# Centring by TensorE, a reciprocal on ScalarE and seven spread transfers in a convolution-attention-experts kernel

**Trace summary.** The page is one execution under the profiler, slowest core; times in us unless marked ns, Lnnn a source line. Parts: engine busy times, 40 slices in busy tenths (PEclk is TensorE's granted clock), DMA queues, the critical chain, the costliest instruction groups (busy, mean ns, idle before and its releaser), DMA issues. The chain is left out here.

```text
span 6938.2 us, 130381 instructions
## 1 busy us (share of the span) xinstructions
PE 6357.1 (92%) x50102; PEld 2418.2 (35%) x50102; DVE 5095.7 (73%) x9427; ACT 4241.3 (61%) x9488; POOL 4828.9 (70%) x3347
## 2 busy tenths in 40 slices
PE   5999999999999999999999999999999997999999
PEld 1333333333333333333333333333333333444443
DVE  5877777777777777777777777777777772666665
ACT  2566666666666666666666666666666664666665
POOL 2777777777777777777777777778788785223332
PEclk8999999999999999999999999999999998999999
DMA  2111111111111111111111111111111102333443
GB/s 38 22 36 36 36 36 36 36 36 36 36 36 36 27 36 36 32 35 36 36 36 36 36 36 36 36 33 33 30 33 31 35 22 60 103 105 104 107 106 93
DMA packets 300489, 312.50 MB, mean 45 GB/s; under 512 B 218216, under 2 KB 275952, under 8 KB 295776
## 3 DMA queue, kind: packets, MB, share of 16 engines
q1 hardware_dynamic: 282976, 252.78, 15.2%
q0 software_dynamic: 16896, 51.40, 3.7%
HBM read 162.23 MB, written 77.18 MB: 35 GB/s over the span
## 5 line engine op out<-in xcount | busy, mean ns | idle before, releaser
L556 DVE TENSOR_REDUCE part_max<-bank 128x1 f32<-128x448 f32 x5600 | 3155.2, 611 | 738.9 <-PE bank L756 728.1
L710 ACT ACTIVATE probs<-bank 128x392 f32<-128x392 f32 x6400 | 2725.7, 501 | 1428.3 <-PE bank L763 1416.4
L756 PE MATMUL bank<-ks,qs 96*128 96x448 f16 x5600 | 2037.1, 364 | 401.3 <-DMA ks<-parts 273.9
L466 POOL TENSOR_TENSOR psum<-probs 128x784 f32<-128x784 f32 x1024 | 1915.4, 1871 | 635.3 <-ACT probs L710 618.8
L469 POOL TENSOR_TENSOR psum<-psum,probs 128x784 f32<-128x784 f32 x1024 | 1917.8, 1873 | 149.5 <-POOL psum L466 2.2
L763 PE MATMUL bank<-qs,ks 98*128 98x392 f16 x6400 | 1940.9, 334 | 49.4 <-ACT probs L710 39.8
L775 PE MATMUL bank<-probs,vs 128*32 128x392 f32 x12288 | 1623.3, 517 | 7.1 <-DVE psum L616 5.0
L777 PE MATMUL bank<-psum,ones 128*32 128x392 f32 x4096 | 1609.6, 517 | 0.0
L756 PEld LDWEIGHTS bank<-ks,qs 96*128 96x128 f16 x5600 | 545.8, 97 | 1566.4 <-DVE part_max L556 827.8
L763 PEld LDWEIGHTS bank<-qs,ks 98*128 98x128 f16 x6400 | 618.2, 98 | 858.2 <-ACT probs L710 538.9
L1085 ACT ACTIVATE h<-l_bank,xin 128x392 f32<-128x392 f32 x1024 | 637.9, 673 | 416.2 <-PE l_bank L1179 416.2
(11 more groups left out here) (147 smaller groups left out, 5276.9 us busy)
## 6 DMA issues: line engine op xcount, KB each, us to landing
xin<-in_x_dram SPq DMA_DIRECT2D x64, 784.0 KB, 8.6
xs<-x_dram SPq DMA_DIRECT2D x512, 98.0 KB, 2.5
xpk<-in_x_dram SPq DMA_DIRECT2D x64, 392.0 KB, 12.8
feat<-xn POOLq DMA_DIRECT2D x32, 784.0 KB, 6.2
t_dram<-t SPq DMA_DIRECT2D x32, 784.0 KB, 3.4
x_dram<-xn SPq DMA_DIRECT2D x32, 784.0 KB, 5.0
res<-t_dram SPq DMA_DIRECT2D x256, 98.0 KB, 2.6
out_dram<-fin POOLq DMA_DIRECT2D x256, 98.0 KB, 2.8
```

The source lines that it names most:

```text
L466: gp.tensor_tensor(into, one, two, ALU.add).then_inc(sum_part, 1)
L556: v.tensor_reduce(part_max[:, b, m:m + 1], m_bank[place.bank()][:, 0:MW], AX.X, ALU.max).then_inc(m_used, 1)
L710: s.activation(probs[:, held(c, k), :], s_bank[n % 3][:, 0:2 * QW], ACT.Exp, scale=scale).then_inc(p_ready, 1)
L756: mm(m_bank[place.bank()][:, 0:MW], qs[par][0:KS, b * P:(b + 1) * P], ks[par][0:KS, m * MW:(m + 1) * MW], start=True, stop=True).then_inc( ...
```

**Old kernel.**

| | before |
| --- | --- |
| median of three runs | 6934.01 us |
| profiled execution, time | 6940.09 us |
| its span | 6938.2 us |
| TensorE busy | 6357.1 us (92%) |
| VectorE busy | 5095.7 us (73%) |
| ScalarE busy | 4241.3 us (61%) |
| GpSimd busy | 4828.9 us (70%) |
| idle of TensorE before L756, all of it | 401.3 us |
| of it ended by the transfer `ks<-parts` | 273.9 us |

**Task.**

```python
x = x + conv3x3(group_norm(x), sign(weight))
t = to_tokens(x)                       # (32, 3136, 64)
n = layernorm(t)                       # over the 64 features
Q, K, V = n @ W_q, n @ W_k, n @ W_v    # 32 features each
w = softmax(Q @ K.T / sqrt(32))        # 3136 x 3136 for each image
t = t + (w @ V) @ W_o + b_o + n
t = t + experts(layernorm(t))          # 8 experts, gates from the mean over images
```

**Modification.** Three parts of the computation take another form, and the order is set anew. The layer norms' mean matmul takes the matrix `centre = ident - block` in place of `block`, so that PSUM holds the centred values; ScalarE squares them from there and copies them out, and VectorE subtracts nothing. The reciprocal of the softmax denominator is exp(-ln) on ScalarE in place of two halves on VectorE. The row sums of the rest block come by a matmul with `ones_rest` (ones in 64 rows, zeros in the others) in the fourth column tile, in place of an addition on VectorE. The spread has 7 transfers in place of 9: the parts are stored by chunk and half, the high keys and the low remainder are next to each other, the queries go in 3 transfers and the keys in 4. The places of the order change, and the row-maximum matmuls are spread over it by the work of TensorE and VectorE in each interval, no longer evenly.

```diff
-PARTS = 9
+PARTS = 7
-DVE_LAG = 0
+DVE_LAG = 0.06
-VISIT_AT, DOOR = 0, 1
-SUM_LAG, APPLY_LAG, REST_LAG = 2.7, 2.81, 10.88
+VISIT_AT, DOOR = 0.13, 1
+SUM_LAG, APPLY_LAG, REST_LAG = 3.01, 2.05, 0.7
-PREPARE_AT = (0.39, 2.59, 5.85, 7.59, 11.39, 13.86, 17.16, 25.86, 29.36, 32.79, 36.09, 40.12)
+PREPARE_AT = (1.65, 5.68, 7.39, 10.01, 13.79, 15.48, 17.59, 27.42, 30.81, 34.37, 37.44, 41.12)
-PROJ_AT, SPREAD_AFTER = 6.12, 5.89
-VALUES_AT = (50.8, 58.67)
-BORDER, LAST_MAX = 58.0, -5.16
-ROW_AFTER = (1.2, 2.2, 3.02, 3.46)
+PROJ_AT, SPREAD_AFTER = 4.69, 1.85
+VALUES_AT = (47.28, 57.77)
+BORDER, LAST_MAX = 56.34, 0.52
+ROW_AFTER = (0.96, 1.94, 3.2, 3.46)
...
+WORK = {"score": (0.0, 0.165), "value": (0.0, 0.66 * TURN + 0.22), "project": (0.0, 0.85), "divide": (0.33, 0.0),
+        "stats": (0.53, 0.0), "moments": (0.8, 0.0), "pair": (0.5, 0.25), "shift": (0.2, 0.0), "conv": (0.48, 2.0), "mean": (0.0, 0.66),
+        "var": (0.0, 0.66), "proj": (0.48, 0.5), "values": (1.8, 1.0)}
+MAX_WORK, BALANCE = (0.53, 0.19), 0.6
...
+    loads = []
     for a, b in spans:
-        share = round(count * (b - first) / (last - first)) - len(places)
+        there = [WORK.get(kind, (0.0, 0.0)) for at, _, kind, _ in order if a <= at < b]
+        loads.append([sum(w[e] for w in there) for e in range(2)])
+    rate = (sum(w[0] for w in loads) + count * MAX_WORK[0]) / (sum(w[1] for w in loads) + count * MAX_WORK[1])
+    even = [count * (b - a) / (last - first) for a, b in spans]
+    shares = [(rate * w[1] - w[0]) / (MAX_WORK[0] - rate * MAX_WORK[1]) for w in loads]
+    shares = [max(BALANCE * m + (1 - BALANCE) * n, 0.0) for m, n in zip(shares, even)]
+    shares = [m * count / sum(shares) for m in shares]
+    places, total = [], 0.0
+    for (a, b), m in zip(spans, shares):
+        total += m
+        share = round(total) - len(places)
...
-        parts = sb("parts", [P, 2, HALF], F16)
+        parts = sb("parts", [P, QC, 2, QW], F16)
...
-                        q_hi, k_hi, q_lo, k_lo = (slice(j * U, (j + 1) * U) for j in range(4))
-                        for j, part in enumerate((q_hi, q_lo, q_hi)):
-                            for h in range(2):
-                                sp.dma_start(by_chunk(qs[par], slice(j * U, (j + 1) * U))[:, h], parts[part, h, :].rearrange("p (c i) -> p c i", i=QW)).then_inc(qk_ready, 16)
-                        for j, part in enumerate((k_hi, k_hi, k_lo)):
-                            sp.dma_start(ks[par][j * U:(j + 1) * U, 0:S], parts[part].rearrange("p h n -> p (h n)")).then_inc(qk_ready, 16)
+                        q_lo, k_both, k_hi, q_hi = slice(0, U), slice(U, 3 * U), slice(2 * U, 3 * U), slice(3 * U, P)
+                        for j, part in enumerate((q_hi, q_hi, q_lo)):
+                            sp.dma_start(qs[par][j * U:(j + 1) * U, 0:S], parts[part].rearrange("u c h i -> u (c h i)")).then_inc(qk_ready, 16)
+                        for to, part in ((slice(0, 2 * U), k_both), (slice(2 * U, KS), k_hi)):
+                            for h in range(2):
+                                sp.dma_start(ks[par][to, h * HALF:(h + 1) * HALF].rearrange("u (c i) -> u c i", i=QW), parts[part, :, h, :]).then_inc(qk_ready, 16)
...
+                v.tensor_tensor(centre[:], ident[:], block[:], ALU.subtract)
...
-                        elif kind == "mean":
-                            q, = a
-                            dve.wait_ge(mean_done, im.count(CH, q + 1))
-                            v.tensor_tensor(piece(xn, q), piece(tres, q), xb[:, 0:CW], ALU.subtract).then_inc(x_used, 1)
...
-                    elif kind == "rest":
-                        c, = a
-                        rest, at = slice(0, S - BLOCKS * P), ((c + 1) * TURNS_OF - 1) % (SUMS // TURN) * TURN + TURN - 1
-                        dve.wait_ge(p_ready, im.count(QC * KB, (c + 1) * KB))
-                        dve.wait_ge(sum_ready, im.count(QC * TURNS_OF, (c + 1) * TURNS_OF))
-                        v.tensor_tensor(psum[rest, at, :], psum[rest, at, :], probs[rest, HELD, :], ALU.add).then_inc(rest_ready, 1)
...
-                        if n < 2:
-                            half = slice(n * QW // 2, (n + 1) * QW // 2)
-                            v.reciprocal(rden[:, half], xb[:, QW + half.start:QW + half.stop]).then_inc(divided, 1)
-                            return
...
-                            act.wait_ge(x_used, place.x(place.x_use + 1))
-                            s.activation(sq[:, q % 2, :], piece(xn, q), ACT.Square).then_inc(sq_ready, 1)
+                            act.wait_ge(mean_done, im.count(CH, q + 1))
+                            s.activation(sq[:, q % 2, :], xb[:, 0:CW], ACT.Square).then_inc(sq_ready, 1)
+                            s.activation(piece(xn, q), xb[:, 0:CW], ACT.Copy).then_inc(x_used, 1)
...
+                    elif kind == "den":
+                        c, = a
+                        den = rden[:]
+                        act.wait_ge(proj_done, im.count(QC, c + 1))
+                        s.activation(den, xb[:, QW:2 * QW], ACT.Ln).then_inc(den_ready, 1)
+                        act.wait_ge(den_ready, im.count(2 * QC, 2 * c + 1))
+                        s.activation(den, den, ACT.Exp, scale=-1.0).then_inc(den_ready, 1)
...
-                            mm(o_bank[GROUP * U:P, 0:2 * QW], ones[:], psum[:, (c * ROUNDS + r) % SUMS, :], start=r == 0, stop=r + 1 == ROUNDS)
+                            mm(o_bank[GROUP * U:P, 0:2 * QW], ones[:], psum[:, (c * ROUNDS + r) % SUMS, :], start=r == 0, stop=False)
                         if TURN * g + TURN == ROUNDS:
+                            pe.wait_ge(p_ready, im.count(QC * KB, (c + 1) * KB))
+                            mm(o_bank[GROUP * U:P, 0:2 * QW], ones_rest[:], probs[:, HELD, :], start=False, stop=True)
...
-                            mm(xb[:, 0:CW], block[:], piece(t2[:, par, :], q), start=True, stop=True).then_inc(mean2_done, 1)
+                            mm(xb[:, 0:CW], centre[:], piece(t2[:, par, :], q), start=True, stop=True).then_inc(mean2_done, 1)
...
-                        mm(xb[:, 0:CW], block[:], piece(tres, q), start=True, stop=True).then_inc(mean_done, 1)
+                        mm(xb[:, 0:CW], centre[:], piece(tres, q), start=True, stop=True).then_inc(mean_done, 1)
```

More of the change, by code:

```diff
@@ L74 @@
 THIRD = 2 * (-(-QW // GROUP))
-DVE_LAG = 0
+DVE_LAG = 0.06
 VALUE_AFTER = HELD - VISIT
-VISIT_AT, DOOR = 0, 1
-SUM_LAG, APPLY_LAG, REST_LAG = 2.7, 2.81, 10.88
-GATHER_AFTER, PROJECT_AFTER, DIVIDE_AFTER, DIVIDE_STEP = -0.19, 2.75, 0.1, 0.73
-STATS_AT, STATS_STEP, PAD_AT, PAD_STEP = 75.86, 2.15, 117.81, 18.09
-PREPARE_AT = (0.39, 2.59, 5.85, 7.59, 11.39, 13.86, 17.16, 25.86, 29.36, 32.79, 36.09, 40.12)
-NORMS_AT = (73.7, 76.5, 79.78, 83.31, 85.67, 88.75, 98.15, 105.7)
-PROJ_AT, SPREAD_AFTER = 6.12, 5.89
-VALUES_AT = (50.8, 58.67)
-BORDER, LAST_MAX = 58.0, -5.16
-ROW_AFTER = (1.2, 2.2, 3.02, 3.46)
-FETCH_AT, STORE_AT = 52.59, 125.04
+VISIT_AT, DOOR = 0.13, 1
+SUM_LAG, APPLY_LAG, REST_LAG = 3.01, 2.05, 0.7
+GATHER_AFTER, PROJECT_AFTER, DEN_AFTER, DIVIDE_AFTER, DIVIDE_STEP = 0.35, 2.81, 0.96, 2.2, 1.0
+STATS_AT, STATS_STEP, PAD_AT, PAD_STEP = 75.86, 2.7, 118.84, 17.71
+PREPARE_AT = (1.65, 5.68, 7.39, 10.01, 13.79, 15.48, 17.59, 27.42, 30.81, 34.37, 37.44, 41.12)
+NORMS_AT = (73.7, 77.39, 80.61, 83.14, 85.52, 88.63, 98.33, 105.76)
+PROJ_AT, SPREAD_AFTER = 4.69, 1.85
+VALUES_AT = (47.28, 57.77)
+BORDER, LAST_MAX = 56.34, 0.52
+ROW_AFTER = (0.96, 1.94, 3.2, 3.46)
+FETCH_AT, STORE_AT = 53.27, 142.64
 def visit_at(n):
@@ L99, in beside_visit, with max_places @@
     return -int((edge - at) // VISIT) * VISIT + edge + 0.03
-def max_places(first, last, count):
+WORK = {"score": (0.0, 0.165), "value": (0.0, 0.66 * TURN + 0.22), "project": (0.0, 0.85), "divide": (0.33, 0.0),
+        "stats": (0.53, 0.0), "moments": (0.8, 0.0), "pair": (0.5, 0.25), "shift": (0.2, 0.0), "conv": (0.48, 2.0), "mean": (0.0, 0.66),
+        "var": (0.0, 0.66), "proj": (0.48, 0.5), "values": (1.8, 1.0)}
+MAX_WORK, BALANCE = (0.53, 0.19), 0.6
+def max_places(order, first, last, count):
     edge = (VALUE_AFTER + VISIT_AT) % VISIT
@@ L107, in max_places @@
     spans = list(zip(marks, marks[1:]))
-    places = []
+    loads = []
     for a, b in spans:
-        share = round(count * (b - first) / (last - first)) - len(places)
+        there = [WORK.get(kind, (0.0, 0.0)) for at, _, kind, _ in order if a <= at < b]
[9 more added lines that the diff above has]
+        share = round(total) - len(places)
         early = max(share - DOOR, 0)
@@ L124, in timeline @@
         order.append((c * BLOCKS + BLOCKS - 0.3, "attend", "score", (c, BLOCKS)))
-        order.append((c * BLOCKS + BLOCKS + REST_LAG, "attend", "rest", (c,)))
         for g in range(ROUNDS // TURN):
@@ L135, in timeline @@
         order.append((at, stage, "project", (c,)))
-        order += [(at + DIVIDE_AFTER + DIVIDE_STEP * n + lag, stage, "divide", (c, n)) for n in range(4)]
+        order.append((at + DEN_AFTER, stage, "den", (c,)))
```

(56 more changed lines are left out.)

**Forecast.** The prediction took TensorE as the engine the others wait for, its large idle stretch being the wait for spread operands. Its terms summed to 6.5 us less an image, 208 us over 32 images, giving 6726 us, range 6630 to 6870.

**After the run.** Run time went down by 5.9%.

The kernel after takes 6528.17 us (median of four runs, 6523.01 to 6536.22) against 6936.08 us for the kernel before on the same chip: a ratio of 0.9413, 95% interval 0.9397 to 0.9429, or 407.9 us less. The forecast was 6726 us, 6630 to 6870: the direction was right, the gain twice as large as forecast.

The account below looks back on a forecast made before the run.

Parts of the forecast that it names:

- the term for the clock: Slow TensorE matmuls after the wait for spread operands: estimated 2 us an image, of which 1.5 us would go.
- the waits on VectorE: VectorE loses row-sum addition, reciprocals and centring, which shortens buffer waits by perhaps 1 us an image.
- The wait for the spread: TensorE's wait before the next image's first row-maximum matmul, 8.8 us an image: about 6 us goes, 2 to 3 remain.
- The added ones matmul: Rest-block ones matmul on TensorE, eight times 0.518 us an image: half shows beside three short ones, 2 us more.
- The slower case of the forecast: Row transfers still before the spread, wait whole, extra matmul showing in full (133 us): 7067 us; chance of slower 0.06.

**Why the direction was right and the size was not.**

The main cause is the wait of TensorE for the next image's spread operands, and the low clock beside it. In the kernel before, the spread transfers stood on SyncE's queue behind eight row-maximum transfers and were issued 5.94 us after their data were ready; TensorE idled 8.8 us an image. In the kernel after, the spread is issued 0.03 us after its data, and the wait is 1.5 us. With these two groups of transfers swapped on that queue and nothing else, the kernel took 6740.7 us against 6933.3 us: 193 us of the 408. With the whole new order and the old forms it took 6672.8 us (261 us less), with the new forms alone 6919.1 us (15 us less).

The forecast had this mechanism right. The step that failed is the term for the clock: it counted 1.5 us an image for the slow matmuls after the one long wait, and 4.3 us went, since the clock also fell a second time in most slots, away from that wait. That is 2.8 us of the 6.9 us an image by which the forecast fell short. About 3 us more of the gain stay unplaced, and the waits on VectorE were put too low (1 us forecast; 4.2 us went and 1.8 us of new waits came).

On the queue, the Trainium skill says in "DMA: Bandwidth & Descriptors", section "Anatomy of one DMA — SWDGE (gpsimd) path", that the DMA engines do not wait on semaphores and that such a wait is made by the issuing sequencer before dispatch. The section is about transfers that GpSimd issues; on SyncE's queue the trace agrees: in one slot of the kernel before SyncE stood until the row maxima were written at 3061.68 us, then took 4.88 us for the eight row transfers, and the spread, ready at 3060.71 us, stood behind them.

Point by point, per image, where the forecast had 6.5 us less and 13.4 us (177.6 to 164.2 us a slot) were measured:

- **The wait for the spread: about 6 us less.** Right in cause, a little small: 7.3 us less. Its parts were 1.3 us for two transfers fewer and 4.9 us for the row transfers, less 1.3 us for an earlier first use; these make 4.9 us and leave a wait of 3.9 us, so that the 6 us, with 2 to 3 us left, did not come out of them and are in part luck. The row transfers held the spread for 5.9 us, not 4.9: to the 4.9 us of issuing comes 1.0 us in which the queue waited for the row maxima. Seven transfers in place of nine shortened the issuing by 0.83 us (6.22 to 5.39 us), not 1.3 us.
- **The clock: 1.5 us less.** This is the term that was mis-sized most. The forecast read one stretch around the wait (granted clock 0.80) and counted 2 us, of which 1.5 us would go. Over 3000 us of steady work the granted clock was 0.96 before and 1.00 after. Before, TensorE was busy at the lower level for 5.4 us an image behind the wait and for 3.3 us at a second fall, where no transfer was waited for (granted clock 0.66 from 3186 to 3191 us, behind small waits on VectorE); after, for 0.2 us. At half the clock that is 2.7 + 1.7 - 0.1 = 4.3 us, an estimate from these rows. The Trainium skill, "TensorE: Matmul & The Clock Gate", section "What's actually happening", says that the clock is gated by how busy TensorE has lately been; the rows agree, 0.50 behind the 8.6 us wait and 1.00 in the same part of a slot in the kernel after. The second fall is gone with the new order and the old forms too; which of its places did that was not tested.
- **Waits on VectorE: perhaps 1 us less.** Too small: 4.2 us an image went, while 1.8 us of new waits came on the remainder, on the attention output and on ScalarE's probabilities.
- **The added ones matmul: 2 us more, since half of it would show.** Too small, in the other direction: 3.6 us more. The forecast counted one matmul of 0.518 us a chunk; the trace has two for each such matmul of the program, one 0.33 us behind the other (128 in an image where the program has 64, and two here). The next lines show how far the last short matmuls of a chunk are from TensorE's next work, before and after.

The timeline of the kernel before at the end of a chunk (start us, us, engine, line):

```profile
1100.32 0.40 PE L781 MATMUL bank<-probs,vs 128*32 128x132 f32 x6
1100.65 0.36 PE L756 MATMUL bank<-ks,qs 96*128 96x448 f16 x1
```

and that of the kernel after:

```profile
3010.43 0.29 PE L786 MATMUL bank<-probs,vs 128*32 128x132 f32 x3
3010.45 0.49 PE L783 MATMUL bank<-probs,ones_rest 128*32 128x392 f32 x1
3010.55 0.28 PE L786 MATMUL bank<-probs,vs 128*32 128x132 f32 x3
3010.78 0.49 PE L783 MATMUL bank<-probs,ones_rest 128*32 128x392 f32 x1
3011.21 0.36 PE L762 MATMUL bank<-ks,qs 96*128 96x448 f16 x1
```

From the first short matmul to the next work it was 0.33 us and is 0.78 us, and it is so in every chunk of the steady stretch at full clock (0.327 and 0.774 us in the mean): 0.45 us a chunk, 3.6 us an image. Two ones matmuls at 0.33 us apart are 0.66 us, so about two thirds of the price shows and not half: the short ones beside them (at most 132 columns against 392) hide the rest at most. The slower case of the forecast, 133 us for the matmul in full, had the same miscount.

These terms sum to 7.3 + 4.3 + 4.2 - 1.8 - 3.6 = 10.4 us of the 13.4. The other 3.0 us are nearly all working time and not waiting: TensorE's idle time fell by 10.0 us an image, and 9.7 us of that are the waits above; its busy time fell by 3.4 us (162.9 to 159.5 us), where the clock and the ones matmul account for 0.7 us. What made the rest of the work shorter stays open.

What the forecast did not price at all is where the row-maximum matmuls stand. With them spread evenly, the kernel after took 6691.0 us, 163 us more: the last full group of row maxima of the image in attention came later, its transfers held the spread back by 1.93 us again, the wait rose to 4.0 us, and TensorE was busy at the lower clock level for 5.1 us an image. The forecast's strongest way to a slower kernel, the row transfers still standing before the spread, was thus the right thing to fear; the new placement is what kept them clear.

The parts do not simply add. The new forms were worth 15 us by themselves and nothing measurable with the queue swapped (ratio 0.9711 against 0.9712), but 71 us on top of the new order (6672.8 to 6601.8 us, both with nine transfers). TensorE waited longer on ScalarE's probabilities with the forms at the old places (2.3 against 1.1 us an image) and at the new ones too (1.7 against 0.9 us), so this wait does not tell the two apart; which of the new places makes the forms pay was not settled. The seven transfers were worth 74 us in the kernel after (6601.8 us with nine): 0.9 us an image of wait, 28 us in 32 images, and 2.6 us an image less work at the lower clock level, about 42 us in 32 images.

**What to carry to other kernels.**

A long wait on a transfer may be a matter of the order on its queue: compare when the data were ready with when the transfer was issued, and look what the queue issued, or waited for, in between. Price the low clock over whole periods and not after one wait, and count only the time in which TensorE works at the lower level: what it idles there is already in the wait. Count the matmuls of a new form in the trace of an old one like it, not in the program. When work moves off one engine, expect it to pay only where the order of the others lets the freed time through; test order and work apart.

**What the runs showed of the hardware that was not expected.**

A difference of under a microsecond in a wait went along with a lower clock: with a mean wait of 2.3 us an image (nine transfers) TensorE worked 2.8 us an image at the lower level, with 1.5 us (seven) 0.2 us, and the two kernels differ by 74 us where the wait alone explains 28 us. The mean wait does not settle it by itself: the new order with the old forms also waited 2.3 us, and worked 1.6 us at the lower level. And a 32-column float32 ones matmul in the free column tile ran as two matmuls 0.33 us apart and added 0.45 us a chunk, so that the shorter matmuls beside it (at most 132 columns against 392) hid no more than a third of its 0.66 us.
